# A decoder layer on one core: the routing stage's segments placed one step differently against the delta rule

**Profile.** How to read it: one execution, slowest core, us unless ns; L and a number is a source line. 1 busy time by engine, 2 the same in 40 slices (tenths; PEclk the granted TensorE clock), 3 DMA queues, 4 the chain that set the end, 5 groups by cost and what they waited for, 6 DMA issues and landing times. The chain is left out here.

```text
span 1633.4 us, 24753 instructions
## 1 busy us (share of the span) xinstructions
PE 1269.8 (78%) x8512; PEld 1053.7 (65%) x8512; DVE 1057.3 (65%) x2387; ACT 739.6 (45%) x1185; POOL 390.1 (24%) x301
## 2 busy tenths in 40 slices
PE   5875888688778768876886787687767279999992
PEld 4764776576657557755765675576544269999992
DVE  4965965885678378748855884785242456676764
ACT  1321764465355636554654555365349032333320
POOL 3202203311411241133113212411112203332223
PEclk7895997798789788878997798889667589999996
DMA  7100000000000000000000000000020014445314
GB/s 297 42 1 21 7 1 20 8 21 1 28 7 15 1 28 10 10 20 8 20 0 23 11 14 0 22 7 14 28 85 13 14 50 101 102 128 141 94 20 122
DMA packets 37798, 63.59 MB, mean 39 GB/s; under 512 B 8573, under 2 KB 27494, under 8 KB 34762
## 3 DMA queue, kind: packets, MB, share of 16 engines
q1 hardware_dynamic: 28250, 44.75, 8.3%
q0 software_dynamic: 9456, 17.71, 4.8%
HBM read 39.36 MB, written 22.09 MB: 38 GB/s over the span
## 5 line engine op out<-in xcount | busy, mean ns | idle before, releaser
L1252 DVE SCALAR_TENSOR_TENSOR acc<-vpad,msw,acc 128x256 f32<-128x256 f32 x736 | 327.4, 512 | 5.1
L967 ACT ACTIVATE nhat<-bank 120x512 f32<-120x512 f32 x320 | 174.1, 600 | 83.8 <-PE bank L556 83.1
L556 PE MATMUL bank<-ixp,sel 97*120 97x256 bf16 x640 | 132.4, 333 | 62.2 <-ACT nhat L967 48.5
L1074 ACT ACTIVATE nhat<-nhat 120x2048 f32<-120x2048 f32 x80 | 153.3, 1916 | 4.4
L556 PEld LDWEIGHTS bank<-ixp,sel 97*120 97x120 bf16 x640 | 86.8, 162 | 96.4 <-ACT nhat L967 71.0
L1750 POOL TENSOR_TENSOR prod<-gs,Qs 128x512 f32<-128x512 f32 x40 | 51.8, 1295 | 388.9 <-ACT gs L967 251.4
L967 ACT ACTIVATE W<-bank 128x512 f32<-128x512 f32 x168 | 95.8, 598 | 102.5 <-PE bank L556 56.4
L556 PE MATMUL bank<-w_part,hT_part 128*128 128x256 f32 x1152 | 140.1, 283 | 0.0
L556 PEld LDWEIGHTS bank<-w_part,hT_part 128*128 128x128 f32 x1152 | 138.7, 192 | 0.0
L556 PE MATMUL bank<-xeT_part,w_part 128*128 128x512 f32 (+1 forms) x768 | 135.8, 338 | 1.5 <-DVE xeT_part L1562 1.5
L1800 POOL DMA_INDIRECT y_rows<-ye,yrow_i x48 | 77.3, 1610 | 223.2 <-DVE ye L1612 215.5
(11 more groups left out here) (253 smaller groups left out, 2501.6 us busy)
## 6 DMA issues: line engine op xcount, KB each, us to landing
w<-in_w SPq DMA_DIRECT2D x16, 1024.0 KB, 9.0
expert_in<-gs POOLq DMA_DIRECT2D x6, 1056.0 KB, 12.4
xe<-expert_in SPq DMA_DIRECT2D x8, 792.0 KB, 6.1
xT<-in_xT SPq DMA_DIRECT2D x8, 256.0 KB, 2.9
xT_fusion<-in_xT SPq DMA_DIRECT2D x8, 256.0 KB, 2.5
x_tok<-in_x_tok SPq DMA_DIRECT2D x8, 256.0 KB, 2.6
y_rows<-x SPq DMA_DIRECT2D x8, 256.0 KB, 2.5
fx<-y_rows SPq DMA_DIRECT2D x8, 256.0 KB, 4.0
```

The source lines that it names most:

```text
L556: return nc.tensor.matmul(o, lhsT, rhs, start=first, stop=last)
L967: nc.scalar.activation(dst, view(bank), func, **kw).then_inc(was_read(ring, use), 1)
L1074: act.activation(nhat[half][:, :, :], nhat[half][:, :, :], ACT.Relu, scale=-1.0, bias=1.0).then_inc(sem["nhat"], 1)
L1252: ins = dve.scalar_tensor_tensor(dst, src, w, dst, ALU.mult, ALU.add)
```

**Starting point.**

| | before |
|---|---|
| median of 3 runs | 1642.81 us (1638.8 to 1644.34) |
| the profiled execution's own time | 1635.19 us |
| its span in the trace | 1633.4 us |
| mean granted TensorE clock | 0.843 |
| PE busy | 1269.8 us (78%) |
| DVE busy | 1057.3 us (65%) |
| ACT busy | 739.6 us (45%) |
| POOL busy | 390.1 us (24%) |

**Task.**

```python
x = layernorm(x + delta_rule_attention(x))            # chunks, inverse of a triangular matrix
...
sk = 0.5 * (w0 * gather(Kh, i0) + w1 * gather(Kh, i1))   # NK = 5 sampled keys
sv = 0.5 * (w0 * gather(Vh, i0) + w1 * gather(Vh, i1))
scores = einsum('bhqd,bhqkd->bhqk', Qh / sqrt(HD), sk)
attn = softmax(scores, axis=-1)                       # max, exp, sum over the 5 keys
ctx = einsum('bhqk,bhqkd->bhqd', attn, sv)
x = layernorm(x + ctx @ Wo.T + bo)
probs = softmax(x @ w_router)                         # 8 experts
gate, eidx = top_k(probs, 2)
pos = cumsum(one_hot(eidx)) - 1                       # slot of each token at its expert
...
x = layernorm(x + experts(x, gate, eidx, pos))
```

**Change tried.** The steps of the segments of R are set anew. The maximum ("max") goes from step 6 to step 5; "exp" and "ctx" go from 6 to 7; each segment from "ctxT" to "slots" goes one step down. Nothing else differs: the same instructions are issued, in another order.

```diff
     B=[0, 1, 2, 4, 6, 7, 8, 9, 10, 12, 12, 13, 14, 16, 17, 18, 19, 20, 21, 25, 26, 27, 27, 27,
        28, 30, 32, 33, 34, 34, 35],
-    R=[2, 3, 4, 4, 6, 6, 6, 8, 9, 10, 11, 12, 13, 15, 17],
+    R=[2, 3, 4, 4, 5, 7, 7, 9, 10, 11, 12, 13, 14, 16, 18],
```

**Estimate beforehand.** VectorE was taken to set the pace up to Tb's eviction. At most 3.8 us at the exponentials and another 6 us in the inverse, against 4 us for later routing, gave about -6 us: 1637 us, range 1618 to 1656 us.

**After the run.** Change in run time: +1.4%.

The changed kernel takes 1668.48 us (1666.24 to 1672.75, 4 runs) against 1643.57 us for the kernel before, measured beside it: ratio 1.0142, 95% interval 1.008 to 1.0204. It is slower, by about 25 us. The profiled execution of after took 1670.26 us. Its page begins with the span, then busy time by engine; of part 2 the granted TensorE clock in 40 slices is shown.

The account below looks back on a forecast made before the run.

Parts of the forecast that it names:

- ScalarE no longer waits for the maximum: Before the eight exponentials: waits of 26.0 us in all go, but Tb moves only 0.47 us each, at most 3.8 us.
- The output projection behind the transposes of T8: On TensorE: the 1.99 us projection moves later, so the inverse goes on earlier; half survives in six iterations, 6 us gained.
- The later routing chain: In the routing stage: its projection and top-k, now later, meet other evictions; a cost taken as 4 us.
- The strongest way to a slower kernel: VectorE waits about 1.91 us for the exponential behind distances and rectifier in seven woven iterations, giving about 1656 us.
- the sum itself: Whole kernel: gains at the exponentials and the inverse less the later routing chain's cost, about -6 us, giving 1637 us.
- the change adds no work: Whole kernel: the opening claim that the reordering adds no work; no time of its own was given.

**Why the prediction was wrong.**

The prediction forecast 1637 us, a gain of 6 us, with 1618 to 1656 us as the range. The kernel took 1668.5 us, 25 us more than before.

**The main cause.** In each iteration of the delta rule TensorE computes a small fusion network: it waits about 2 us for ScalarE's copy of the network's statistics, then runs the hidden products, and VectorE takes the logits. Call the five iterations in which all four stages run full. In three of the five full iterations of the changed kernel's trace, and in none of the old one's, TensorE's granted clock fell to 1.2 GHz inside the hidden products, right behind that wait. Each such iteration lost 6.1 to 6.6 us between the statistics and the logits, against the same iteration before, 18.9 of the 27.1 us that the five lost together; a product of 0.69 us took 1.22 us. When TensorE was given four throwaway products in that wait, the changed kernel went from 1668.5 to 1636.9 us and the kernel before from 1644.8 to 1629.8 us, and their difference shrank from 24.9 to 7.2 us. So some 18 of the 25 us go with the clock behind this wait. The part of the change that brings it on is the later place of the segments from the context's transposes to the slots: that part alone took 1669.6 us, the moved maximum, exponential and context sums alone 1651.3 us, the same as the 1649.6 us of the kernel before beside it. The wait lies some 40 us behind the last of the moved segments, in instructions that the diff leaves in their order.

The Trainium skill, page "TensorE: Matmul & The Clock Gate", section "HAM oscillation — how this bites in real kernels", describes a kernel whose products start at half rate again after every wait of 3 to 5 us between its bursts. This case's traces agree on the effect, 0.69 against 1.22 us, and show it behind shorter waits: waits of 2.01 to 2.15 us were followed by the fall in 19 full iterations, and waits of 1.79 to 2.10 us were not in 11 others.

**Step by step.** U, T32T and V are products of the inverse, each evicted by VectorE, as Tb is.

- *ScalarE no longer waits for the maximum.* Right: 26.0 us of waiting became 3.2 us. Right too that this is worth little, as VectorE sets Tb: in four of the five full iterations Tb was evicted within 0.4 us of its old place.
- *The output projection behind the transposes of T8 lets the inverse go on earlier, worth 6 us.* The direction was right: U was evicted 3.0 us earlier in the third full iteration. It was lost at once, because the top-k, now behind U, held T32T's eviction: 67.80 us into the iteration before, 67.82 after.
- *The later routing chain costs 4 us.* Too little at the spot: the slot positions came 5.4 us later in the third full iteration, TensorE waited 4.07 us before T32T with its clock falling, and V was 2.0 us late. Some of this was given back by the statistics, where 0.3 us were left in that iteration and 8.7 us in all five. But it is not the main loss. With the top-k put back ahead of U the kernel took 1675.3 us, and with the wait before T32T filled by products 1684.3 us, though the statistics then came earlier than in the old kernel, by 0.6 and 2.3 us over the five. With the wait for the statistics filled and this wait left in, the statistics came only 0.6 us later, over the five, than in the old order with the same filling.
- *The strongest way to a slower kernel: VectorE waits for the exponential behind the rectifier, about 1.9 us per iteration.* Wrong in place: those waits sum to 11.6 us in 4, of which 10.47 us lie in the last woven run, where the exponential now waits for the first distances. The kernel with the maximum, exponential and context sums alone moved did not become slower by it.
- *The step that failed* is the sum itself. It went from "the change adds no work" to adding durations of the old trace as if each instruction kept its own, and so put the clock's term at nothing. TensorE's products do not keep theirs; the mean granted clock stood on the page, 0.843 of full speed, and was left out of the argument and out of the range. In the traces, time at 1.2 GHz rose from 512 to 597 us.

**What stays open.** Why the later tail makes the clock fall behind this wait more often was not settled. In the 30 full iterations traced without products in the wait, the clock had risen 2.1 to 2.5 us before the wait began in the 11 where it then held, and 2.6 to 3.9 us before it in the 19 where it fell. That the tail shifts this rise against the wait fits these rows, but by which of its moves no run told. How often the old kernel's clock falls there in a typical execution is not known: its one trace is of an execution that took 1635.2 us, 9.6 us under the 1644.8 above, and the kernel with the maximum, exponential and context sums alone moved, as fast by its median, had two such falls in its trace, of an execution that took 1657.9 us. The 7.2 us left between the two orders with the wait filled are clear of the spread of their ten runs each, and their cause is open: the two traced executions took nearly the same time, with spans that differ by 0.7 us. Of the 4.9 us by which the first iteration is longer in the trace of after, 4.2 lie between statistics and logits, at a fallen clock as well, and no moved segment runs there. The traces of the two other kernels with the later tail and no filled wait show it too (18.4 and 18.6 us from statistics to logits), the one with the maximum, exponential and context sums alone moved does not (12.6 us). With one execution of each, chance is not ruled out.

**What to carry to other kernels.**

When the page shows a granted clock well below 1, as the 0.843 here, a reordering can have a second price besides its waits: here the clock fell more often some 40 us behind the moved segments. In a table of busy time and granted clock by stretches of a few us, look for waits of TensorE with the clock falling behind them, and ask which long products come next. A few throwaway products in such a wait are a cheap trial: here they were worth 15 us in the old order and 32 us in the new one, more than any order tried. They have to go to the right wait: in another one, 4 us long, they made nothing faster. Time several executions before a single trace is trusted: the kernel before had a mean granted clock of 0.846 in an execution of 1632.0 us and of 0.825 in one of 1653.5 us.

**What the runs showed of the hardware that was not expected.**

- The wait for the statistics, 1.79 to 2.15 us long, was followed by a fall of the clock in 19 of 30 full iterations and not in the other 11.
- TensorE's waits of 7.5 to 8.2 us for VectorE's eviction of Tb are all still there in the changed kernel with the statistics wait filled, and its full iterations take as long as those of the old order with the same filling (758.4 and 759.8 us): these longer waits cost nothing that shows.
- Adding work made the kernel faster: 8 more recorded matrix instructions per iteration, and 31.6 us less.
- A fall of the clock that is removed at one place can be followed by one at another. With the wait before T32T filled, the clock held there, and the hidden products ran at 1.2 GHz in five full iterations in place of three, in one trace of each.
